# Four graph layers on eight cores: layer 2's gathers in pairs of tiles, and another order of work at the opening of layer 3

### What is the reference?

```python
# layer 2: attention over edges
Wh = h @ W
e = leaky_relu(s_i[:, None] + s_j[None, :], 0.2); e = where(adj == 0, -inf, e)
x = x + softmax(e) @ Wh
h = relu(layernorm(x))
# layer 3: one bilinear form per edge type
e[k] = leaky_relu(einsum('id,d,jd->ij', h, A[k], h), 0.2)
alpha = -9e15; alpha = where(adj == t + 1, e[t], alpha) for t in 0..3
x = x + softmax(alpha) @ h
```

### What was edited?

- Layer 2 gathers tiles 0-1, 2-3, 4-5 and 6-7 as pairs. Pairs 0-1 and 2-3 are no longer taken by VectorE: it inverts the sums (`invert`), ScalarE scales (`scale_out`) and GpSimd adds (`join_out`), in between the `weigh` steps of the second half. The first transposes of layer 3 stand ahead of the last two gather steps.
- The norm of tiles 0-3 is shared by ScalarE and VectorE. The ScalarE events hT_hi and src_hi of tiles 0-3 stand behind the norm of tiles 4-5 as before; `take` of tiles 6-7 on VectorE stands now behind hT_lo of tiles 0-3. Tiles 6-7 are centred by ScalarE.
- Layer 3 opens with rows 0, 2 and 1 over the first half of the keys, without the term of src_lo; this term (`close`) follows behind the transposes of tiles 4-7. Two runs of warming matmuls, of 7 and of 6, are left out.
- The witness reduction and its verdict stand behind the second peak and between the first two `mix` steps.

```diff
+CENTRED_ON_ACT = ((3, 6, 8),)
+CENTRED_APART = ((3, 2, 4),)
+FIRST_CELLS = (0, 2, 1)
...
@@ -78,6 +81,8 @@
 
     if (layer, b, e) == (1, 0, 4):
         return [("norm", 1, 0, 2, "act"), ("norm", 1, 2, 4, "act")]
+    if (layer, b, e) == (3, 0, 4):
+        return [("norm", 3, 0, 2, "act"), ("centre", 3, 2, 4, "dve"), ("norm", 3, 2, 4, "dve")]
...
-    order += [("stats", 3) + g2, ("rstd", 3) + g2, ("warm", 6, (3,) + g2, SPARE)]
     if all_types:
+        order += [("stats", 3) + g2, ("rstd", 3) + g2, ("warm", 6, (3,) + g2, SPARE)]
...
     late = (3, g1[0], g2[1], 0)
-    order += norm(3, *g2) + [("empty",) + t0, ("fill", "turn_h") + late, ("empty", "turn_h") + late]
-    return order + edge_attention(("empty", "scaled") + late)
-
-
-def edge_attention(scaled):
+    return order + edge_attention(late)
+
+
+def edge_attention(late):
+
+    g0, g1, g2 = GROUPS[3]
+    t0 = ("empty", "turn_h", 3) + g0 + (0,)
 
...
-    order = [("cells", 0, 0), ("cells", 1, 0)]
-    order += [("witness_rows",), ("rise", 0, 0), ("bend", 0, 0), scaled, ("rise", 1, 0), ("bend", 1, 0)]
-    order += cell(0, 1) + cell(1, 1) + [("witness_count",), ("witness_redo",)] + cell(2) + cell(3) + [("peak", 0)]
-    order += cell(4) + [("cells", 5, None), ("rise", 5, None), ("cells", 6, None), ("rise", 6, None)]
-    order += [("peak_spread", 0), ("peak_shift", 0), ("bend", 5, None), ("cells", 7, None), ("spend", 0)]
-    order += [("rise", 7, None), ("bend", 6, None), ("bend", 7, None), ("peak", 1), ("mix", 0, 0), ("spend", 1)]
-    order += [("mix", 0, 1), ("peak_spread", 1)] + weights(2) + [("peak_shift", 1)] + weights(3)
+    order = [t0, ("take",) + g2, ("stats", 3) + g2, ("rstd", 3) + g2]
+    order += [("cells", j, 0) for j in FIRST_CELLS] + [("empty", "scaled", 3) + g0 + (0,)]
+    order += [("centre", 3) + g2 + ("act",)] + norm(3, *g2) + [("fill", "turn_h") + late, ("close",)]
+    order += [("rise", 0, 0), ("bend", 0, 0), ("empty", "turn_h") + late]
+    for j in FIRST_CELLS[1:]:
+        order += [("rise", j, 0), ("bend", j, 0)]
+    order += cell(3, 0) + cell(0, 1) + [("empty", "scaled") + late] + cell(1, 1) + cell(2, 1) + cell(3, 1)
+    order += [("peak", 0)] + cell(4) + [("cells", 5, None), ("rise", 5, None), ("peak_spread", 0)]
+    order += [("cells", 6, None), ("rise", 6, None), ("peak_shift", 0), ("bend", 5, None), ("cells", 7, None)]
+    order += [("spend", 0), ("rise", 7, None), ("bend", 6, None), ("bend", 7, None), ("peak", 1), ("mix", 0, 0)]
+    order += [("spend", 1), ("witness_rows",), ("witness_count",), ("mix", 0, 1), ("witness_redo",)]
+    order += [("peak_spread", 1)] + weights(2) + [("peak_shift", 1)] + weights(3)
     order += [("mix", 0, 2), ("mix", 0, 3)]
...
+    order += [("empty",) + w2, ("empty",) + w3]
+    a, b, c, d = [[("gather", t, t + 2, j) for j in range(R)] for t in range(0, R, 2)]
+    order += [a[0], b[0], a[1], b[1], a[2], a[3], b[2], a[4], a[5], b[3], a[6], a[7]] + b[4:]
+    order += [("weigh", 0, j) for j in range(R)] + [("witness", r) for r in range(WITNESSED_IN_1, R - 1)]
+    order += [("weigh", 1, 0), ("invert", 0, 2), ("scale_out", 0, 2), ("join_out", 0, 2), ("witness", R - 1)]
+    order += [("words", 0), ("weigh", 1, 1), ("weigh", 1, 2), ("weigh", 1, 3), ("invert", 2, 4), ("scale_out", 2, 4)]
+    order += [("join_out", 2, 4), ("row_stats", 3, 0, 2), ("weigh", 1, 4), ("weigh", 1, 5), ("words", 1)]
     g0, g1, g2 = GROUPS[3]
-    t0 = ("turn_h", 3) + g0 + (0,)
-    order += [("stats", 3) + g0, ("rstd", 3) + g0] + norm(3, *g0)
-    order += [("gather", 4, 6, j) for j in range(R)] + [("take", 4, 6), ("stats", 3) + g1, ("rstd", 3) + g1]
-    order += norm(3, *g1)
-    order += [("gather", 6, 8, j) for j in range(R)] + [("warm", 7, "taken", SPARE)]
-    order += [("fill",) + t0, ("take", 6, 8)]
+    order += [("stats", 3) + g0, ("rstd", 3) + g0, ("weigh", 1, 6), ("weigh", 1, 7)] + norm(3, *g0)
+    order += [c[0], c[1], c[2], c[3], d[0], c[4], c[5], d[1], d[2], c[6], d[3], c[7], d[4], d[5]]
+    order += [("fill", "turn_h", 3) + g0 + (0,), d[6], d[7]]
+    order += [("take",) + g1, ("stats", 3) + g1, ("rstd", 3) + g1] + norm(3, *g1)
...
-            hi_steps = [ev[1:] for ev in order if ev[0] == "empty" and ev[1] in HI_KINDS]
...
                 return st[0] == "scaled" or st[:3] == ("turn_h", 3, 0)
+
+            def scaled_apart(st):
+
+                return not all_types and st[:3] == ("turn_h", 3, 0)
...
+                        elif ev[0] == "join_out":
+
+                            _, b, e = ev
+                            pool.wait_ge(scaled_out, e // 2)
+                            nc.gpsimd.tensor_tensor(xs[:, b:e, :], xs[:, b:e, :], upd[:, b:e, :], ALU.add
+                                                    ).then_inc(joined_out, 1)
                         elif ev[0] == "words":
 
                             j = ev[1]
                             for r in range(R):
                                 pool.wait_ge(adj_turned[r], 16)
-                            wait_weighed(pool, 1, R - 1)
...
-                            if (j, only) == (0, 0):
+                            firsts = [(cell_banks(k)[:, 0:HALF], slice(k * P, (k + 1) * P)) for k in FIRST_CELLS]
+                            if (j, only) == (FIRST_CELLS[0], 0):
                                 wait_emptied(pe, rows_of("wh", 2, 0, R))
-                                pe.wait_ge(x_added, added(2, R))
-                                firsts = [(cell_banks(k)[:, 0:HALF], slice(k * P, (k + 1) * P)) for k in range(2)]
+                                wait_taken(pe, 6)
                                 wait_hi(pe, rows_of("turn_h", 3, 0, 4))
                                 for bank, qs in firsts:
                                     nc.tensor.matmul(bank, src_hi[:, 0, qs], hT_hi[:, 0:HALF], start=True, stop=False)
...
-                                for k, (bank, qs) in enumerate(firsts):
-                                    mm = nc.tensor.matmul(bank, src_lo[:, 0, qs], hT_hi[:, 0:HALF], start=False,
-                                                          stop=k not in MASKED_ON_PE)
-                                    if k in MASKED_ON_PE:
-                                        mm = nc.tensor.matmul(bank, ident_bf[:, :], minus[:, k, 0:HALF], start=False,
-                                                              stop=True)
-                                    mm.then_inc(cells_ready, 1)
-                            if only == 0:
+                                for k in MASKED_ON_PE:
+                                    nc.tensor.matmul(cell_banks(k)[:, 0:HALF], ident_bf[:, :], minus[:, k, 0:HALF],
+                                                     start=False, stop=False)
+                            if only == 0 and j in FIRST_CELLS:
                                 continue
                             if j > 2:
-                                pe.wait_ge(bent, bent_upto(j - 3))
-                            wait_emptied(pe, [s for s in dve_steps if scales_queries(s) and s[2] <= j < s[3]])
+                                last = [k for k, st in enumerate(bends) if st[0] == j - 3 and st[1] in (only, None)]
+                                pe.wait_ge(bent, (last[0] if last else bent_upto(j - 3) - 1) + 1)
+                            wait_emptied(pe, [s for s in dve_steps if s[0] == "scaled" and s[2] <= j < s[3]])
...
+                        elif ev[0] == "close":
+
+                            wait_emptied(pe, [s for s in dve_steps if s[0] == "scaled" and s[2] == 0])
+                            for k in FIRST_CELLS:
+                                nc.tensor.matmul(cell_banks(k)[:, 0:HALF], src_lo[:, 0, k * P:(k + 1) * P], hT_hi[:, 0:HALF],
+                                                 start=False, stop=True).then_inc(cells_ready, 1)
+
                         elif ev[0] == "peak_spread":
 
                             k = ev[1]
                             pe.wait_ge(peak3_done, k + 1)
                             if k:
-                                pe.wait_ge(shift3_done, k)
-                            else:
                                 pe.wait_ge(redo_ready, 1)
                             nc.tensor.matmul(peak_cells, peak3[:, k:k + 1].to_broadcast([P, P]), ident[:, :],
                                              start=True, stop=True).then_inc(spread3_done, 1)
...
                         elif ev[0] == "witness_count":
 
                             pe.wait_ge(witness_done, 1)
-                            wait_emptied(pe, [s for s in dve_steps if s[0] == "scaled"])
+                            pe.wait_ge(shift3_done, 1)
...
+                        elif ev[0] == "centre" and ev[4] == "act":
+
+                            _, layer, b, e, _ = ev
+                            act.wait_ge(stats_done, 2 * rstd_of(layer, b, e))
+                            for r in range(b, e):
+                                ins = nc.scalar.activation(hn[:, r, :], xs[:, r, :], ACT.Relu,
```

(82 more changed lines are left out.)

### What does the profiler show before the change?

The page is one execution under the profiler, slowest core; times in us unless marked ns, Lnnn a source line. Parts: engine busy times, 40 slices in busy tenths (PEclk is TensorE's granted clock), DMA queues, the critical chain, the costliest instruction groups (busy, mean ns, idle before and its releaser), DMA issues.

```text
span 130.0 us, 2907 instructions; the slowest of 8 cores (128.9 to 130.0 us)
## 1 busy us (share of the span) xinstructions
PE 117.0 (90%) x1039; PEld 92.5 (71%) x1039; DVE 104.1 (80%) x330; ACT 78.6 (60%) x152; POOL 51.0 (39%) x71
## 2 busy tenths in 40 slices
PE   5989989998979989989996999999999997999940
PEld 5966446435556579968996799999863444999930
DVE  0577889598798898973989789999989798799860
ACT  3057484984857577789616369800667589979300
POOL 2389448599999943510473100006520000000300
PEclk9999999999999999999999999999999999999998
DMA  2987999964899999990000000000000000000050
GB/s 78 225 192 94 108 144 164 166 67 81 162 170 136 189 194 166 143 220 16 0 5 0 0 0 5 0 0 5 3 0 0 0 0 0 5 0 5 0 153 19
DMA packets 24881, 9.47 MB, mean 73 GB/s; under 512 B 21408, under 2 KB 23584, under 8 KB 24864
## 3 DMA queue, kind: packets, MB, share of 16 engines
q1 hardware_dynamic: 23296, 6.95, 31.8%
q0 software_dynamic: 1152, 2.10, 11.7%
q10 hardware_dynamic: 416, 0.20, 0.5%
HBM read 5.57 MB, written 0.52 MB: 47 GB/s over the span
## 4 chain that ended last, share of the span: by engine, by line
PE 39%; DVE 27%; ACT 12%; POOL 9%; issue 6%; DMA 3%; DVEq 0%; ACTq 0%; POOLq 0%
DVE weighed_late L1767 4%; PE turned L1139 3%; ACT hn L1294 3%; PE scores L1139 3%; DMA xs<-in_x 3%; POOL rstd L744 3%; PE out_ps L1139 2%; DVE z L1767 2%; DVE z L1506 2%; POOL val_lo L842 2%; DVE stats L1557 2%; POOL src_lo L776 2%; ACT probs L1443 2%; PE out_ps L850 2%; DVE scores L1686 2%
## 5 line engine op out<-in xcount | busy, mean ns | idle before, releaser
L1294 ACT ACTIVATE hn<-xs,norm_bias,rstd 128x128 f32<-128x128 f32 x20 | 8.5, 485 | 17.0 <-POOL norm_bias L751 16.8
L744 POOL TENSOR_TENSOR rstd<-var_eps,minus_half 128x4 f32<-128x4 f32 (+2 forms) x12 | 9.8, 817 | 10.6 <-DVE minus_mean L1564 10.3
L776 POOL TENSOR_TENSOR src_lo<-probs,src_hi 128x1024 f16<-128x1024 f32 x6 | 12.8, 2133 | 0.5
L850 PE MATMUL out_ps<-ident 128*128 128x128 f32 x76 | 11.5, 319 | 1.6 <-POOL ident L734 1.6
L1443 ACT ACTIVATE probs<-z,exp_bias 128x1024 f32<-128x1024 f32 x8 | 9.2, 1152 | 5.7 <-DVE exp_bias L1496 4.0
L850 PEld LDWEIGHTS out_ps<-ident 128*128 128x128 f32 x76 | 11.0, 233 | 1.6 <-POOL ident L734 1.6
L829 POOL TENSOR_TENSOR xs<-xs,upd 128x256 f32<-128x256 f32 x2 | 1.5, 753 | 27.1 <-ACT upd L1415 27.1
L1357 ACT ACTIVATE src_lo<-scores 128x512 f32<-128x512 f32 x12 | 7.0, 596 | 4.8 <-DVE scores L1686 4.8
L1506 DVE CUSTOM_DVE_ANT_0 z<-scores,src_lo 128x512 f32<-128x512 f32 x12 | 8.2, 688 | 1.9 <-ACT src_lo L1357 1.7
L1433 ACT ACTIVATE squares<-code,minus_half 128x1024 bf16<-128x1024 f16 x8 | 9.3, 1158 | 0.6
L1686 DVE COPY_PREDICATED scores<-code,scores 128x512 f32<-128x512 int16 x12 | 8.3, 689 | 1.6 <-PE scores L676 1.2
(11 more groups left out here) (326 smaller groups left out, 367.7 us busy)
## 6 DMA issues: line engine op xcount, KB each, us to landing
code<-in_adj POOLq DMA_DIRECT2D x8, 256.0 KB, 9.0
xs<-in_x SPq DMA_DIRECT2D x2, 256.0 KB, 3.8
w_later<-in_later SPq DMA_DIRECT2D x1, 384.0 KB, 7.1
w_early<-in_early SPq DMA_DIRECT2D x1, 256.0 KB, 5.7
out_x<-xs SPq DMA_DIRECT2D x2, 128.0 KB, 2.2
w_early<-in_early SPq DMA_DIRECT2D x1, 195.5 KB, 5.9
codeT<-code SPq DMA_TRANSPOSE x8, 3.4
out_x<-xs ACTq DMA_DIRECT2D x1, 128.0 KB, 2.2
```

Of the source, the lines that this page charges most:

```text
L744: ins = nc.gpsimd.tensor_tensor(rstd[:, b:e], var_eps[:, b:e], minus_half[:, b:e], ALU.pow)
L776: nc.gpsimd.tensor_tensor(lo, probs[:, t % 2, :], hi, ALU.subtract).then_inc(crossed_lo, 1)
L850: nc.tensor.matmul(bank[:, 0:P], ident[:, :], ident[:, :], start=True, stop=True)
L1294: ins = nc.scalar.activation(hn[:, r, :], xs[:, r, :], ACT.Relu, scale=rstd[:, r:r + 1], bias=norm_bias[:, r:r + 1])
```

### How long did it take before?

| | before |
|---|---|
| time, median of 3 runs | 132.02 us (131.41 to 132.06) |
| span of the profiled execution, slowest core | 130.0 us |
| spans of the eight cores | 128.9 to 130.0 us |
| mean granted TensorE clock of the cores | 0.991 to 1.000 |
| TensorE busy | 117.0 us (90%) |
| VectorE busy | 104.1 us (80%) |
| ScalarE busy | 78.6 us (60%) |
| GpSimd busy | 51.0 us (39%) |
| share of the chain that ended last: TensorE, VectorE, ScalarE, GpSimd | 39%, 27%, 12%, 9% |

### Did it help?

Change in run time: +5.4%.

The changed kernel takes 139.08 us (138.16 to 139.67) against 132.04 us before: 1.054 times as long, 95% interval 1.050 to 1.058, so 7.0 us slower. The way was forecast; the size lies 0.7 us above the range.

What follows compares the result with a forecast made beforehand. The prediction took VectorE's queue and its waits to bound the kernel where the change acts. The last bend came +2.7 us late, the second mix with the verdict +4.6: 132.0 + 4.6 = 136.6, stated as 136.4 us, range 134.0 to 138.4.

Steps and rivals of the forecast that it cites:

- The earlier transposes wouldn't be used: Opening of layer 3: first transposes come earlier without use, as ScalarE still normalizes tiles 4 and 5 first; src_hi ends near 95.8 us.
- VectorE's work before the take of tiles 4 and 5 would stay about equal: VectorE before that take: work about equal, so this ends near 94.6 us as before.
- Its way to the other side: Tiles 4 and 5 reached some 2.5 us sooner, last take not delayed, opening gains about 2 us: 131.0 us; chance of faster 0.06.
- The take of tiles 6 and 7 would start 3.9 us later: VectorE takes tiles 6 and 7 behind hT_lo, which waits for src_hi: about 96.5 us, not 92.57.
- the same 3.2 us: Statistics, rstd and norm of tiles 6 and 7 need 3.2 us again, before the second transposes and closing terms.
- 1.2 us would come back by the last bend: Eight cell matmuls done ahead, witness operations (1.4 us) gone before first bend: last bend ends near 114.4 us, not 111.7 (+2.7).
- The verdict would add 1.9 us between the last bend and the second mix: TensorE's verdict waits for VectorE's witness rows before the second mix: 114.4 + 0.15 + 1.4 + 0.2 gives 116.1 us.
- The clock "may cost some besides": Idle TensorE without warming matmuls may cost some clock besides; no size given.
- +4.6 us at the second mix: Second mix at 116.1 us against 111.55 before, +4.6 us.
- From there TensorE was the limit: From the second mix on, TensorE is the limit as before; 132.0 + 4.6 = 136.6 us.

### Why the prediction had the way right and the size too small

**The cause.** The new order makes the engines wait, and the granted clock falls on top; no single part makes the 7.0 us. All moments here are counted from the start of the first weighing in layer 2. With 12 and 8 warming matmuls in the two gaps that the change had opened on TensorE, every core keeps the full clock; VectorE's last operation then ends 6.32 us later than before (55.25 and 48.93 us). The parts:

- 2.20 us, the largest, is the take of tiles 6 and 7 in VectorE's queue behind hT_lo of tiles 0-3. With this alone put right the first bend starts at 23.52 us and not at 25.72, and the last operation ends 2.20 us sooner.
- 1.83 us is the verdict between TensorE's first two mixes.
- 1.14 us lies between the first bend and the end of the last (13.67 us and not 12.53).
- 1.15 us stays ahead of the first bend. VectorE reaches its takes 1.22 us late; that this makes the 1.15 us is not shown by a run.

The end of the kernel, behind the last operation, is shorter than before (2.2 to 3.1 us on the cores and not 3.1 to 4.3; why was not tested) and gives some of it back, so at full clock the time is 137.66 us, 5.6 us above the 132.04 us of the kernel before. The fall of the clock adds 1.4 us: 139.08 us.

**The earlier transposes wouldn't be used: right.** ScalarE has the norm of tiles 4 and 5 ahead of hT_hi. It ran at 95.85 us on core 0 (18.23 us from the first weighing), and src_hi ended 20.16 us from the first weighing, against 19.02 before.

**VectorE's work before the take of tiles 4 and 5 would stay about equal: wrong, by 1.2 us.** That take started at 15.13 us from the first weighing and not at 13.90. The prediction only counted operations. Its way to the other side, in which tiles 4 and 5 were reached some 2.5 us sooner, is refuted by the same number. The eight weighings of the second half took 6.69 us and not 5.38; two of them took 1.22 and 1.21 us and not 0.67, each beside one of the additions that the change gave to GpSimd (1.16 and 1.04 us long). The rest is the waits and small operations put in between, less the four multiply-adds that VectorE no longer makes. That the additions are what lengthened the weighings rests on their place in time and on two runs: with the mask tiles moved away and the additions left, the eight weighings still took 6.58 us; in the kernel before, with mask tiles beside them and no additions, they took 5.38 us. No run took the additions alone.

**The take of tiles 6 and 7 would start 3.9 us later: right in kind, too small.** It started 5.05 us later (15.76 and 20.81): 3.83 us by the queue, where 3.9 was forecast, and the 1.22 us of the point above. The trace shows it as 3.05 us in which VectorE had nothing to do but wait for src_hi. With hT_lo put behind the take, the norm behind the take ended 2.4 us earlier and the kernel took 137.09 us, 2.0 us less. The forecast gave this norm the same 3.2 us from the start of the take; it took 3.53 us, as src_lo stood in between.

**1.2 us would come back by the last bend: too much.** The forecast counted eight cell matmuls done ahead and 1.4 us of witness operations that no longer stand before the first bend. Between the start of the take and the end of the last bend the changed kernel at full clock gained 0.56 us (5.05 late, then 4.49 late). Up to the first bend the forecast was not too bold: from the norm of tiles 6 and 7 to that bend it took 1.38 us and not 3.45. But the norm came 0.37 us later behind the take, and from the first bend to the end of the last it took 13.67 us and not 12.53. Of these 1.14 us, 0.61 is hT_lo of tiles 4-7, which stood ahead of the first bend and stands behind it now, and 0.49 is idle time of VectorE (0.95 and 0.49 us before, 1.21 and 0.72 now). The 1.21 us came behind a wait for a bank: the matmuls of row 4 can't start before the last bend of row 1. Work done ahead on one engine helps only as far as the next steps find their operands and a free bank.

**The verdict would add 1.9 us between the last bend and the second mix: right.** From the first to the second mix it took 3.70 us and not 1.86. From the end of the last bend to the second mix the verdict added 1.83 us. With the verdict alone moved to where it stood before, the kernel took 137.97 us, only 1.1 us less: there TensorE waits 1.31 us for src_lo, and 0.9 of the 1.84 us are lost again.

**The clock "may cost some besides" and stood in the sum with nothing: it cost 1.4 us.** After gaps of 2.99 and 1.98 us core 0's cell matmuls started 0.43 us apart, and the granted clock from 102 to 110 us was 0.57, so mostly the lower of the two levels, 1.2 GHz, where before it was 2.4 GHz. Core 0 ended 2.0 us behind a core at full clock. The page "TensorE: Matmul & The Clock Gate" of the Trainium skill, Part 1, gives 426.7 ns from start to start of matmuls with 512 columns while the array is cold and 215.7 ns once it is warm; the traces agree (0.43 and 0.22 us). The forecast's row for this was there: the change took two runs of warming matmuls out. With the gaps filled again by 12 and 8 warming matmuls, and no more than filled, the time was 137.66 us, inside the forecast range of 134.0 to 138.4 us. With too much filling (24 and 16) it was 141.15 us.

**The sum.** Forecast at full clock was +4.6 us at the second mix; measured 6.32. The difference is 1.15 (take) + 0.64 (given back) - 0.07 (verdict) = 1.72 us. From there TensorE was the limit, as forecast: VectorE's last operation is the same 6.32 us late. Two terms that stood at nothing follow, about 0.7 us that the shorter end gives back (6.3 to 5.6) and the 1.4 us of the clock: 136.6 + 1.7 - 0.7 + 1.4 = 139.0 us. So two things together took the time out of the range, the clock at nothing and the late take with too much given back. Either alone would have left it inside: 137.66 us was measured with the clock kept, and 139.08 - 1.72 = 137.4 us is my estimate for the other.

**What the moves together show.** With the take and the verdict both moved the kernel took 136.45 us, and on the cores that kept the clock the two effects add (2.20 and 0.93 us). With the take, the norm, the verdict and the mask tiles moved and the first gap filled, the kernel took 134.23 us, still 1.017 times the kernel before (1.012 to 1.022), on cores at full clock. So the loss isn't only a matter of two misplaced events; gathering in pairs, with emptying by ScalarE and GpSimd and half rows, was no gain in any of the runs.

### What carries over to other kernels?

Where one list orders several engines, follow the event that moved into the queue behind it: "ahead of" on TensorE can be "behind" on VectorE. Work that is done earlier counts only if every engine on the way reaches it earlier, here ScalarE's copy, which stood behind another norm. If a change opens a gap of microseconds in TensorE or removes its warming matmuls, give the clock a term in the sum, at what the following matmuls cost at half rate, and fill such a gap to its length and not beyond.

### What did the hardware show that I had not expected?

- Which of VectorE and GpSimd is slowed depends on the pair and on the order. A mask tile issued into an unbroken row of weighings took 4.67 us and not 1.04; it ended only 0.9 us behind the last of them, and the weighings took nothing more. Beside GpSimd's additions, which began first, single weighings took 1.2 us and not 0.67. Beside the mask tiles the norm of two tiles (one tensor input) took 1.28 us and not 0.48; the second of its two instructions had begun 0.05 us behind a mask tile and ended when that had ended. The page "SBUF — State Buffer" of the Trainium skill, in the section on the two separate sides, calls the shared pair "an exclusive lock, not a bandwidth split": whichever instruction starts first holds it, among them VectorE instructions with two SBUF inputs against a GpSimd one that reads SBUF. The runs agree in that the price fell on the one that came second. Where it was a single instruction, it waited for about the rest of the other (the additions ended at 86.18 and 88.76 us, the weighings beside them at 86.74 and 89.31 on core 0); the mask tile waited for the whole row.
- The loss of clock isn't the same on all cores. In the changed kernel cores 3 and 4 were at full clock again by 102 us and lost nothing by the last bend, cores 0 and 6 lost 2.0 to 2.1 us; with the take moved alone two cores kept the clock all through and six fell (0.987 on average), after the same gap of 3.0 us. A kernel with such a gap is timed by its unluckiest core, and its spans spread over 4 us where they spread over 1.1 us before.
